# GNN layer kernel: sums of the weights from columns of ones beside the products, in place of a b2 matmul

### Which function is being tuned?

```python
x = _layernorm(x + relu(A_norm @ x @ W.T + b))           # layer 0
hi = x @ W1[:H];  hj = x @ W1[H:]
h  = relu(hi[:, :, None, :] + hj[:, None, :, :] + b1)     # 128 x 128 pairs per graph
y  = einsum('bijk,kl->bijl', h, W2) + b2
y  = _layernorm(y, gamma, beta)                           # over l
out = einsum('bij,bijh->bih', adj, y)
x = _layernorm(x + out)
```

### Which lines change?

Behind every 256 values of `a` stand two columns of ones, so that the contraction also gives the sums of the weights of even and of odd nodes; the moving operand has 258 columns in place of 256. `add_b2`, `b2two`, `wn` and POOL's `weights_by_node` go. A third DVE operation, `sum_row`, adds b2 times the picked sum. `project` moves from behind pair 10 to behind pair 11. POOL clears the weights' buffer `z` ahead of everything else, not behind `keep_x1(1)`, and what was needed for `parity` is made behind the first iteration. Declarations and the renamed waits at the end of the kernel are left out of the diff.

```diff
...
-    PE_PROJECT = 10
+    PE_PROJECT = 11
...
-        acc = sb("acc", [N, 2, HID])
+        acc = sb("acc", [N, 2, HID + 1])
+        accb = sb("accb", [N, HID])
...
-        a = sb("a", [N, GROUPS, UNITS * HID])
+        a = sb("a", [N, 2 * GROUPS, 2 * (HID + 1)])
...
+            gp.memset(z[:, :], 0.0).then_inc(filled, 1)
+            gp.memset(a[:, :, 2 * HID:2 * HID + 2], 1.0).then_inc(filled, 1)
             gp.wait_ge(filled, N_FILLED)
...
-            def weights_by_node(s, half):
-                C = HALF // COLG
-                if half == 0:
-                    after_earlier(gp, summed, s - 1)
-                gp.tensor_tensor(wn[:, :, half * C:(half + 1) * C, :], nw[:, 3, :].rearrange("p (c q e) -> p q c e", q=COLG, e=UNITS),
-                                 nw[:, 2, :].rearrange("p (c q e) -> p q c e", q=COLG, e=UNITS), ALU.mult).then_inc(wn_ready, 1)
...
-            gp.memset(z[:, :], 0.0).then_inc(z_clear, 1)
             gp.wait_ge(w2s, 6)
             gp.wait_ge(b2s, 5)
-            gp.wait_ge(z_clear, 1)
...
-                last = ve.bn_stats(st[:, n0:n0 + 2, :].rearrange("p e c -> p (e c)"), a[:, g, 2 * b * HID:2 * b * HID + 2 * HID])
+                last = ve.bn_stats(st[:, n0:n0 + 2, :].rearrange("p e c -> p (e c)"), a[:, 2 * g + b, 0:2 * HID])
...
-                ve.wait_ge(summed, s)
-                ve.tensor_scalar(acc[:, 0, :], contr[:, 0:HID], parity[:, 0:1], None, ALU.mult).then_inc(picking, 1)
+                ve.wait_ge(contracted, half_no(s, 1))
+                ve.tensor_scalar(acc[:, 0, :], contr[:, 0:HID + 1], parity[:, 0:1], None, ALU.mult).then_inc(picking, 1)
...
-                ve.scalar_tensor_tensor(acc[:, 1, :], contr[:, HID:2 * HID], parity[:, 1:2], acc[:, 0, :], ALU.mult, ALU.add,
+                ve.scalar_tensor_tensor(acc[:, 1, :], contr[:, HID + 1:2 * HID + 2], parity[:, 1:2], acc[:, 0, :], ALU.mult, ALU.add).then_inc(picked, 1)
+
+            def sum_row(s):
+
+                ve.wait_ge(picked, s)
+                ve.scalar_tensor_tensor(accb[:, :], b2c[:, :], acc[:, 1, HID:HID + 1], acc[:, 1, 0:HID], ALU.mult, ALU.add,
                                         accum_out=accsum[:, 0:1]).then_inc(acc_sum, 1)
...
-            ve.tensor_tensor(parity[:, :], diag4[:, 0:2], diag4[:, 2:4], ALU.add).then_inc(b2s, 1)
-            for e in range(2):
-                ve.tensor_scalar(b2two[:, e, :], b2raw[:, :], sums[:, 1:2], None, ALU.add).then_inc(b2s, 1)
             ve.wait_ge(uv_early, 1)
             for p in range(LEAD):
                 half_units(p, 0)
                 half_units(p, 1)
             iteration(1, True, False)
+            ve.tensor_tensor(parity[:, :], diag4[:, 0:2], diag4[:, 2:4], ALU.add).then_inc(b2s, 1)
...
-                ac.activation(a[:, 2 * p:2 * p + 2, :].rearrange("p g x -> p (g x)").rearrange("p (c w e) -> p c e w", c=4, e=2),
+                ac.activation(a[:, 4 * p:4 * p + 4, :].rearrange("p c (w e) -> p c e w", e=2)[:, :, :, 0:HID],
...
-                            last = pe.matmul(contr[32 * q:32 * q + 32, 0:2 * HID].rearrange("p (e w) -> p e w", e=2), z[:, at:at + ZW],
-                                             a[:, g, :].rearrange("p (b w e) -> p b e w", b=2, e=2)[:, b, :, :],
-                                             start=(step == 0 and b == 0), stop=False)
+                            last = pe.matmul(contr[32 * q:32 * q + 32, 0:2 * HID + 2].rearrange("p (e w) -> p e w", e=2), z[:, at:at + ZW],
+                                             a[:, 2 * g + b, :].rearrange("p (w e) -> p e w", e=2),
+                                             start=(step == 0 and b == 0), stop=(step == 2 * HSTEPS - 1 and b == 1))
...
-                    last = pe.matmul(contr[32 * q:32 * q + 32, 0:2 * HID], wn[:, q, :, :].rearrange("p c e -> p (c e)"), b2two[:, :, :].rearrange("p e w -> p (e w)"),
-                                     start=False, stop=True)
-                last.then_inc(summed, 1)
...
-                        add_b2(s - 1)
```

More of the change, by code:

```diff
@@ L81, in gnn_two_layer_kernel @@
         b2c = sb("b2c", [N, HID])
-        b2two = sb("b2two", [N, 2, HID])
         parity = sb("parity", [N, 2])
-        acc = sb("acc", [N, 2, HID])
+        acc = sb("acc", [N, 2, HID + 1])
+        accb = sb("accb", [N, HID])
         gammar = sb("gammar", [N, HID])
@@ L115, in gnn_two_layer_kernel @@
         z = sb("z", [N, ZP + ZW * (N // 2)])
-        wn = sb("wn", [N, COLG, GROUPS // COLG, UNITS])
         accsum = sb("accsum", [N, 2])
@@ L146, in gnn_two_layer_kernel @@
         w_ready = sem("w_ready")
-        wn_ready = sem("wn_ready")
         contracted = sem("contracted")
@@ L174, in gnn_two_layer_kernel @@
         uv_late = sem("uv_late")
-        summed = sem("summed")
         picking = sem("picking")
+        picked = sem("picked")
         acc_sum = sem("acc_sum")
@@ L196, in gnn_two_layer_kernel @@
         filled = sem("filled")
-        z_clear = sem("z_clear")
         stored = sem("stored")
@@ L200, in gnn_two_layer_kernel @@
         N_CONST_L0 = 6 * 16
-        N_FILLED = 3
+        N_FILLED = 5
         block = ctx.enter_context(nc.Block())
@@ L388, in iteration @@
                     weights(s - 1, 1, back)
-                    weights_by_node(s - 1, 1)
                 add_uv(s, 2, first)
@@ L400, in iteration @@
                 weights(s, 0, here)
-                weights_by_node(s, 0)
                 if not first:
@@ L487, in scale_gamma @@
                 ve.wait_ge(acc_mean, s)
-                ve.scalar_tensor_tensor(ep[:, 1, :], acc[:, 1, :], accsum[:, 1:2], gammar[:, :], ALU.add, ALU.mult).then_inc(ep_gamma, 1)
+                ve.scalar_tensor_tensor(ep[:, 1, :], accb[:, :], accsum[:, 1:2], gammar[:, :], ALU.add, ALU.mult).then_inc(ep_gamma, 1)
             def end_stats(s):
@@ L541, in iteration @@
                             pick_even(s - 1)
+                        if p == 11 and part == 1 and not first:
+                            pick_odd(s - 1)
                         if p == 11 and part == 2 and not first:
-                            pick_odd(s - 1)
+                            sum_row(s - 1)
                 if last:
@@ L587, in _ @@
             iteration(1, True, False)
+            ve.tensor_tensor(parity[:, :], diag4[:, 0:2], diag4[:, 2:4], ALU.add).then_inc(b2s, 1)
+            ve.wait_ge(b2s, 6)
             with ve.Fori(2, BATCH) as s:
@@ L596, in _ @@
             end = BATCH % SLOTS
-            ve.wait_ge(wn_ready, k - 1)
+            ve.wait_ge(w_ready, k - 1)
             ve.wait_ge(a_stat, BATCH * PAIRS)
@@ L617, in _ @@
             ve.tensor_tensor(z_v, nw[:, 3, :].rearrange("p (u r) -> p u r", r=2), nw[:, 2, :].rearrange("p (u r) -> p u r", r=2), ALU.mult).then_inc(w_ready, 1)
-            ve.tensor_tensor(wn[:, :, C:2 * C, :], nw[:, 3, :].rearrange("p (c q e) -> p q c e", q=COLG, e=UNITS),
-                             nw[:, 2, :].rearrange("p (c q e) -> p q c e", q=COLG, e=UNITS), ALU.mult).then_inc(wn_ready, 1)
             pick_even(BATCH)
             pick_odd(BATCH)
+            sum_row(BATCH)
             level(BATCH)
@@ L784, in contract_half @@
                 if half == 0:
-                    after_earlier(pe, acc_sum, s - 1)
+                    after_earlier(pe, picked, s - 1)
                 pe.wait_ge(w_ready, half_no(s, half))
@@ L861, in _ @@
             contract_half(BATCH, 1)
-            add_b2(BATCH)
 def kernel(x, adj, L0_gnn_W, L0_gnn_b, L1_gnn_W1, L1_gnn_b1, L1_gnn_W2, L1_gnn_b2, L1_gnn_gamma, L1_gnn_beta):
```

### Where does the old version spend its time?

One profiled execution on the slowest core, in us unless ns is written; L12 is line 12 of the kernel. 1 busy time (PEld: TensorE's weight loads), 2 busy tenths in 40 slices (PEclk: granted clock), 3 DMA queues, 4 the chain that ended last, 5 costly groups with the idle time before them and its releaser, 6 DMA issues.

```text
span 2427.1 us, 179241 instructions
## 1 busy us (share of the span) xinstructions
PE 2395.2 (99%) x76858; PEld 2200.4 (91%) x76858; DVE 2304.3 (95%) x8667; ACT 2233.0 (92%) x4996; POOL 1184.5 (49%) x2429
## 2 busy tenths in 40 slices
PE   7999999999999999999999999999999999999998
PEld 6999998989989988999899989999999999989997
DVE  7999999999999999999999999999999999999997
ACT  7999999999999999999999999999999999999996
POOL 3454544544545545545455444544544545445443
PEclk9999999999999999999999999999999999999999
DMA  1000000000000000000000000000000000000000
GB/s 26 9 13 9 13 13 8 13 10 12 13 9 13 13 8 13 12 9 13 8 13 13 8 13 9 12 13 9 13 13 9 13 8 13 13 8 13 13 5 7
DMA packets 39061, 27.36 MB, mean 11 GB/s; under 512 B 4528, under 2 KB 38448, under 8 KB 38448
## 3 DMA queue, kind: packets, MB, share of 16 engines
q1 hardware_dynamic: 37584, 17.06, 2.6%
q10 hardware_dynamic: 864, 0.33, 0.1%
HBM read 13.18 MB, written 4.19 MB: 7 GB/s over the span
## 4 chain that ended last, share of the span: by engine, by line
PE 93%; ACT 4%; issue 2%; DVE 0%; DMA 0%; ACTq 0%; POOL 0%; POOLq 0%; DVEq 0%
PE ring L779 70%; PE contr L795 19%; PE misc L764 3%; ACT a L660 2%; ACT h L651 2%; PE contr L805 1%; DMA b1c<-in_b 0%; ACT x1t L676 0%; ACT h L638 0%; ACT h L643 0%; ACTq L736 0%; DVE st L445 0%; ACT supp_t L672 0%; ACT lnv L681 0%; POOLq L50 0%
## 5 line engine op out<-in xcount | busy, mean ns | idle before, releaser
L779 PE MATMUL ring<-w2m,h 128*32 128x128 f32 x65536 | 1889.5, 273 | 8.6 <-issue 4.7
L779 PEld LDWEIGHTS ring<-w2m,h 128*32 128x32 f32 x65536 | 1824.6, 110 | 42.2 <-issue 22.0
L445 DVE BATCH_NORM_STATS2 st<-a 128x6 f32<-128x256 f32 x4096 | 1442.6, 411 | 102.7 <-ACT a L660 102.1
L660 ACT ACTIVATE a<-ring 128x1024 f32<-128x1024 f32 x1024 | 1197.4, 1170 | 166.5 <-PE ring L779 166.5
L437 DVE TENSOR_SCALAR h<-uv 128x128 f32<-128x128 f32 x3712 | 883.6, 292 | 0.0
L651 ACT ACTIVATE h<-uv 128x128 f32<-128x128 f32 x2564 | 824.6, 416 | 0.1
L343 POOL TENSOR_TENSOR uplusv<-uv 128x512 f32<-128x512 f32 x383 | 400.2, 1045 | 421.1 <-DVE h L437 421.1
L795 PE MATMUL contr<-a,z 128*32 128x256 f32 x8192 | 498.2, 389 | 1.1 <-DVE z L617 1.1
L795 PEld LDWEIGHTS contr<-a,z 128*32 128x32 f32 x8192 | 308.2, 108 | 139.6 <-POOL z L317 2.4
L301 POOL TENSOR_TENSOR nw<-y,var 128x64 f32<-128x64 f32 x127 | 46.6, 367 | 422.3 <-ACT y L686 422.3
L643 ACT ACTIVATE h<-uplusv 128x512 f32<-128x512 f32 x383 | 247.6, 646 | 0.0
(11 more groups left out here) (82 smaller groups left out, 1044.7 us busy)
## 6 DMA issues: line engine op xcount, KB each, us to landing
adjn<-in_adj SPq DMA_DIRECT2D x64, 64.0 KB, 2.0
nodes<-in_x SPq DMA_DIRECT2D x64, 64.0 KB, 2.1
adjt<-in_adj_t SPq DMA_DIRECT2D x64, 64.0 KB, 2.6
out<-adjn SPq DMA_DIRECT2D x64, 64.0 KB, 1.6
ident<-in_ident ACTq DMA_DIRECT2D x1, 64.0 KB, 2.3
w0t<-in_w_t ACTq DMA_DIRECT2D x1, 64.0 KB, 2.4
b0r<-in_b ACTq DMA_DIRECT2D x1, 64.0 KB, 3.1
w2raw<-in_w SPq DMA_DIRECT2D x1, 64.0 KB, 2.9
```

The source lines that it names most:

```text
L445: last = ve.bn_stats(st[:, n0:n0 + 2, :].rearrange("p e c -> p (e c)"), a[:, g, 2 * b * HID:2 * b * HID + 2 * HID])
L660: ac.activation(a[:, 2 * p:2 * p + 2, :].rearrange("p g x -> p (g x)").rearrange("p (c w e) -> p c e w", c=4, e=2), ring[:, r:r + 2, :].re ...
L779: last = pe.matmul(ring[c:c + 32, 2 * TURN[p] + half, HID * e:HID * (e + 1)], h[:, p % HRING, half * UNITS + e, c:c + 32], w2m[:, :], star ...
```

### How fast was the old version?

| what | value |
|---|---|
| median of 3 runs | 2423.09 us (2421.4 to 2427.3) |
| the profiled execution | 2428.93 us, span 2427.1 us |
| busy in the span | PE 2395.2 us (99%), DVE 2304.3 (95%), ACT 2233.0 (92%), POOL 1184.5 (49%) |
| mean granted clock of PE | 0.999 |
| chain that ended last | PE 93%, ACT 4%, issue 2% |
| of it: products L779, contraction L795, b2 matmuls L805 | 70%, 19%, 1% |
| DVE idle before `bn_stats` L445, ended by ACT L660 | 102.7 us in all |
| DVE `pick_odd` L479, mean of one | 336 ns |

### What did the forecast say?

PE was taken to bound the kernel, busy for 99% of the span. From 2423.1 us, 24 net in PE's stream, 3 for the projection and 1.3 at the start left about 2395, stated as 2396 us with 1 us for DVE's waits; range 2389 to 2407.

### What happened to the run time?

Run time went down by 1.1%.

The changed kernel takes 2399.84 us (median of 4 runs, 2395.22 to 2401.13) against 2424.17 us for the kernel before beside it: a ratio of 0.9891, 95% interval 0.9877 to 0.9905, 24 us less by the medians. The ratios in this document are taken over all runs of both kernels, so that they differ a little from the quotient of two medians; this one says 26 us. The two profiled executions (2395.22 and 2428.93 us) lie 34 us apart, more than the medians, so that a sum over a whole trace of idle time carries some of that; PE's busy time fell by 24.6 us (2395.2 to 2370.6). The forecast was 2396 us in a range of 2389 to 2407.

What follows compares the result with a forecast made beforehand.

Steps and rivals of the forecast that it cites:

- The main cause: PE's stream: the b2 matmuls leaving it save 0.43 us a graph, 27.5 us over 64 graphs.
- The projection one slot later: PE: moving it one pair later removes most waits for x1t, 4.7 us in all; 3 us counted.
- The contraction: PE: 2 more columns on 256 cost 0.06 us a graph, 3.6 us in all; ACT's spaced writes cost the same.
- The start: Clearing z during the first loads costs nothing; DVE's first h waits for uv at 16.25, not 17.56: 1.3 us less.
- the one given: DVE: 0.35 us more a graph, 22 us in all, fits its 102.7 us idle time; about 98% busy.
- the case in which its handovers set the period: DVE's idle time is handovers from ACT; sum_row adds 0.35 us a graph, about 2445 us; slower by over 0.3%: 0.03.
- The end: Kernel's end: the b2 matmuls' 0.4 us is exchanged for sum_row's 0.35 us, about nothing.
- The sum: Whole kernel: 2423.1 - 24 - 3 - 1.3, about 2395 us; 1 us allowed for DVE's added waits, 2396 us.

Runs made afterwards that it cites:

- packed: Kernel before with b2 matmuls left out and projection behind pair 11, old tile a, 256 columns, no third DVE operation: 2395.61 us, ratio 0.9857.
- the spaced layout: Kernel before, b2 matmuls left out, projection behind pair 11, 256 columns, tile a laid out as after the change: 2398.21 us, ratio 0.9867.

### Why was the prediction right, and where its terms were off?

**The main cause.** The kernel is faster because 8 instructions a graph, the b2 matmuls, left the stream of PE, which is busy for 99% of the span. The forecast took 0.43 us a graph from the chain of waits, 27.5 us; with those matmuls alone left out of the kernel before, it took 2403.15 us beside 2429.41, 26.3 us less by the medians and 28 by the ratio of all runs (interval 24 to 32). The other explanation, that POOL's dropped copy of the weights freed DVE, falls: with the copy put back into the changed kernel the time was 2406.16 us beside 2403.88, a difference inside the intervals, although DVE's operation that makes the hidden values `h` went from 286 back to 291 ns.

**The projection one slot later: right in kind, two to three times too small.** The forecast counted 3 us from PE's matmul waits for x1t, 4.7 us in all. With the projection back in its old slot the changed kernel took 9.8 us more (2413.66 beside 2403.88); in the kernel before with the b2 matmuls left out, the later slot brought 6.5 us. The step that failed was to price the slot by the matmuls' waits alone: the queue of weight loads waited 14.4 us for x1t, 44 times, where the matmuls show 4.7 us in 13 waits. The cost that the matmul waits do not show stands in the chain: the projection's 16 instructions took 0.56 us on average before and 0.44 us after, 8 us over 64 graphs. That the weight loads' waits cause this is the reading that fits both; no run separates it.

**The contraction: mis-sized, and this is what the projection's extra gain went into.** The forecast was pro rata, 2 columns on 256, 3.6 us in all. In the traces the halves of the contraction went from 3.67 to 3.77 us, which is 128 times 0.10, about 12 us. About half of that stayed when only 256 of the 258 columns were contracted (3.72 us, 393 ns a matmul against 389 before), and it came back with the new tile layout alone (3.66 to 3.71 us, 390 to 393 ns). So the forecast's step "ACT writes the same values in pieces 258 apart, which costs the same" looked at the writer (ACT's moves: 1179 and 1185 ns, in the packed and the new layout), where PE, which sets the time, is the reader. By the times, the changed kernel gives back about 8 us (ratios 0.9891 and 0.9857, so 3 to 13 us by their intervals) against the kernel before with the b2 matmuls left out, the later slot and nothing added. How these 8 us split between layout, columns and DVE's third operation is read from the traces only; the timed differences (about 2 us each for the 256 columns, for the third operation and for the layout) are all inside their intervals.

**The start: missed.** 1.3 us were expected from clearing the weights' buffer early. DVE's first h indeed started 1.4 us sooner (16.13 us, not 17.56), 0.7 us of which is only that PE's first matmul also came earlier; counted from that matmul, `uv`, which this operation reads, was ready 0.5 us later than before. And from PE's first matmul to its first product it took 9.74 us before and after. Ten warm-up matmuls ahead of the first product took 2.50 us in the changed kernel's trace and 1.38 us in that of the kernel before, and DVE's gain vanished behind them. In ten traces, the early clear gave 8.88 us in the only one in which these matmuls were short, and 9.54 to 9.74 us in the others; the late clear gave 9.73 or 9.74 us with short and with long ones. So where the warm-up matmuls were short, the early clear brought 0.86 us. The Trainium skill, page "TensorE: Matmul & The Clock Gate", section "What's actually happening", says that the point at which the clock rises from 1.2 to 2.4 GHz varies from run to run of the same kernel. That would fit durations that differ by a factor of 1.8; but the granted clock in the profile's rows reads 1.00 from 8 to 20 us in all ten traces, so the rows here do not show it, and the cause stays open.

**DVE: followed, for a better reason than the one given.** The forecast added 22 us to DVE and took them from its idle time before the statistics. DVE's busy time stayed at 2304 us, since its h became 19 us shorter in all once POOL's copy was gone; the idle time fell from 102.7 to 67.7 us in this trace and to 76.3 us in a second one of the changed kernel, by the shorter period, where the forecast took 45 us from it (0.7 us a graph). Its "about 98% busy" is also 97% by its own numbers (2304 and 22 us on 2396); 96% was measured. With the third operation left out of the changed kernel it took 2403.35 us, ratio 0.9884 against 0.9893: DVE was not the bound, and the case in which its handovers set the period, 2445 us, did not come. At the start, two small DVE operations took 2.06 and 1.85 us beside POOL's clearing of 1.83 us, and 0.29 and 0.20 us without it. The Trainium skill, page "SBUF — State Buffer", section "SBUF: two separate sides", says that DVE and GpSimd share a pair of ports under an exclusive lock: when DVE's operation runs in a two-port mode, whichever starts first has the pair for its whole instruction and the other waits. The traces agree that DVE's operations end only when the clearing has ended (16.53 and 16.45 us); that DVE's ran in such a mode is not shown, and the first of them is recorded as started 0.15 us ahead of the clearing.

**The end: as forecast.** From the first matmul of the last half to the end of the last operation it is 8.06 us in both traces (2417.07 to 2425.13 and 2383.34 to 2391.40): the b2 matmuls went and DVE's third operation came.

**The sum.** 27 us were forecast and 24 came. That the sum is so near is in part luck, as the errors of its parts cancel: the slot brought 4 to 7 us more than counted, what was added cost some 4 us more, and the start brought nothing measurable where 1.3 us were counted. Each part is known to a few us only, so they need not add up to 24 exactly.

### What carries over to other kernels?

On a saturated PE, count what leaves its stream and multiply; that term was forecast at 27.5 us and measured 26.3. Read the waits of the weight load queue too, not only those of the matmuls: they were 14.4 us where the matmuls showed 4.7, and moving the consumer by one slot of other work took 6.5 to 10 us off. When a tile's layout changes, price the reader on the bound engine as well as the writer: in the traces, two more columns cost the contraction three times their share, about half of it by the new layout alone.

### What did the runs show of the hardware?

- Contraction matmuls of 256 float32 columns read at a step of two elements took 389 to 390 ns from pieces of 256 values and 393 ns from pieces spaced by 258, the same columns; with 258 columns 395 ns. Whether the spacing, the tile's address, or ACT's writes into it make the difference was not tried.
- DVE's h (128x128, float32) took 286 ns on average without POOL's 127 copies of 0.32 us and 291 ns with them: 19 us of busy time for 41 us of POOL's work, and no difference in the kernel's time outside the intervals (2406.16 and 2403.88 us).
- The same ten warm-up matmuls took 1.38 us in four traces, 2.31 us in one and 2.50 us in five, with the late and the early clear among both, at a granted clock that reads 1.00 from 8 to 20 us in all ten.
- The same kernel's times spread by up to 15 us on one chip (2390.41 to 2405.18 us for the spaced layout), so that medians of four to six runs do not resolve terms of 2 to 5 us.
